# Layer-0 attention: the first two query projections moved ahead of the fourth batch's latents, head weights loaded ahead of the smaller constants, the second rotary pair held back

### What does this kernel compute?

```python
q = _rmsnorm(x @ Wqa, q_a_ln_w) @ Wqb            # 192 latents, 16 heads of 128 + 64
q_nope, q_pe = q[..., :128], q[..., 128:]
ckv = x @ Wkva
compressed_kv, k_pe = ckv[..., :64], ckv[..., 64:]
kv = _rmsnorm(compressed_kv, kv_a_ln_w) @ Wkvb   # folded into the query and output weights here
q_pe = q_pe * cos + _rotate_half(q_pe) * sin
k_pe = k_pe * cos + _rotate_half(k_pe) * sin
attn = softmax(mask(einsum(query, key) * scale)); out = einsum(attn, v) @ Wo
```

### What was edited?

The loads are put in another order: two batches of x, the rotary tables and the identity, the other two batches, the head weights, and then the mask, the block of ones, the norm weights and the query tables. ScalarE waits for all nine constants before its first use of a norm weight. VectorE rotates batch 0's keys before it scales the folded query weights. TensorE projects heads 0 and 1 between the latents of batches 2 and 3, and ScalarE copies them out before it takes batch 3's latents. VectorE's 16-bit copies of the values come before the low parts of batch 3's latents. GpSimd starts pair 1 only after VectorE has rotated pair 0 (`s_rope_first` 3). The prologue's tiles lie in another order in SBUF.

```diff
-            for b in range(B):
+            def xt(b):
                 sp.dma_start(xraw[:, :, bass.ts(b, S)], ...).then_inc(s_x[b], 16)
-            for t, n in ((ident, "ident"), (maskf, "mask"), (blockonesf, "blockones"), (qln, "qln"), (kvln, "kvln"),
-                         (cosk, "cosk"), (sink, "sink")):
+
+            xt(0)
+            xt(1)
+            for t, n in ((cosk, "cosk"), (sink, "sink"), (ident, "ident")):
+                sp.dma_start(t[:], ins[n]).then_inc(s_const, 16)
+            xt(2)
+            xt(3)
+            head_w0(0)
+            for t, n in ((maskf, "mask"), (blockonesf, "blockones"), (qln, "qln"), (kvln, "kvln")):
                 sp.dma_start(t[:], ins[n]).then_inc(s_const, 16)
             sp.dma_start(cosq[64:128, :], ins["cosq"]).then_inc(s_const, 16)
             sp.dma_start(sinq[64:128, :], ins["sinq"]).then_inc(s_const, 16)
-            head_w0(0)
...
                 if pair >= 2:
                     pool.wait_ge(a0.projlo, pair)
+                else:
+                    pool.wait_ge(s_rope_first, 3)
...
             latents(2)
-            latents(3)
...
+            pe.wait_ge(s_lo_ev, 3 * NT)
+            pe.wait_ge(s_ltl, 3)
+            project0(0)
+            project0(1)
+            latents(3)
             pe.wait_ge(s_ltl, 3 * B)
             for n in SLOTS_0:
...
-                if head_at0(n) is not None:
+                if head_at0(n) is not None and head_at0(n) >= 2:
                     project0(head_at0(n))
...
             lora_copied(1)
+            act.wait_ge(s_const, 9 * 16)
             wvo_high(0, 6)
...
             latents_high(2)
-            latents_high(3)
...
+            project_copy0(0)
+            project_copy0(1)
+            latents_high(3)
             for n in SLOTS_0:
...
+            keys_rotated(0)
             wq_folded(0, 7)
-            keys_rotated(0)
...
             latents_low(2)
-            latents_low(3)
             dve.wait_ge(s_kn, B)
             nc.vector.tensor_copy(ch[:], kn[:, :, 0:KVL]).then_inc(s_c16, 1)
             dve.wait_ge(s_c16, 1)
             nc.vector.tensor_tensor(cl[:], kn[:, :, 0:KVL], ch[:], ALU.subtract).then_inc(s_c16, 1)
+            latents_low(3)
```

More of the change, by code:

```diff
@@ L269, in build @@
         kn = sb("pro", "kn", [P, NT, P], F32)
[L270 to L275, removed]
+        qn = sb("pro", "qn", [P, NT, 256], F32)
         lora = sb("pro", "lora", [P, NT, LORA], F32)
-        qn = sb("pro", "qn", [P, NT, 256], F32)
         squares = sb("pro", "squares", [P, 256], F32)
@@ L281, in build @@
         ropet = sb("pro", "ropet", [P, 2, TB, 32], F32)
+        maskf = sb("pro", "maskf", [P, P], F32)
+        blockonesf = sb("pro", "blockonesf", [P, P], F32)
+        xraw = sb("pro", "xraw", [P, NC, NT * P], F32)
+        lraw = sb("pro", "lraw", [P, NC, LORA], F32)
+        lh = sb("pro", "lh", [P, NC, LORA], F32R)
+        ll = sb("pro", "ll", [P, NC, LORA], F32R)
         where["ff"] = top
```

### Where does the old version spend its time?

How to read it: one execution, slowest core, us unless ns; L and a number is a source line. 1 busy time by engine, 2 the same in 40 slices (tenths; PEclk the granted TensorE clock), 3 DMA queues, 4 the chain that set the end, 5 groups by cost and what they waited for, 6 DMA issues and landing times.

```text
span 1421.9 us, 28588 instructions
## 1 busy us (share of the span) xinstructions
PE 1294.7 (91%) x10154; PEld 1087.0 (76%) x10154; DVE 997.4 (70%) x1915; ACT 880.4 (62%) x2349; POOL 738.0 (52%) x901
## 2 busy tenths in 40 slices
PE   5668999999999997996999999999999999987995
PEld 4557887887888885665888888988888888875663
DVE  3646666666666685675788877887877878876665
ACT  4446665665666674564666767666766766676554
POOL 1186876786687732455354434444443444443665
PEclk8889999999999999998999999999999999999998
DMA  9011110201101102001000200001000000000000
GB/s 318 15 45 27 58 46 16 67 17 38 24 16 46 24 2 82 1 1 49 1 1 1 72 1 1 2 34 39 2 1 1 24 1 2 1 1 1 16 16 30
DMA packets 15210, 40.50 MB, mean 28 GB/s; under 512 B 3040, under 2 KB 7648, under 8 KB 14048
## 3 DMA queue, kind: packets, MB, share of 16 engines
q1 hardware_dynamic: 15072, 38.69, 8.8%
HBM read 28.20 MB, written 2.10 MB: 21 GB/s over the span
## 4 chain that ended last, share of the span: by engine, by line
PE 78%; DVE 8%; ACT 6%; issue 5%; POOL 2%; SPq 1%; DMA 1%; ACTq 0%; DVEq 0%; POOLq 0%
PE ps L917 68%; PE ps L1022 5%; PE ps L1133 2%; PE ps L1158 2%; ACT y L487 1%; PE ps L1044 1%; DVE fhf L715 1%; DVE ft L709 1%; POOL fhl L527 1%; DVE bnst L476 1%; DMA rawpe<-in_w0pe 1%; ACT fhh L622 1%; DVE p L1700 1%; ACT fsig L654 0%; DVE y L688 0%
## 5 line engine op out<-in xcount | busy, mean ns | idle before, releaser
L1549 DVE TENSOR_TENSOR pTl<-ps,pTh 128x1024 f16<-128x1024 f32 (+3 forms) x128 | 105.3, 823 | 127.5 <-ACT pTh L1282 127.5
L527 POOL TENSOR_TENSOR fhl<-fhf,fhh 128x512 fp32r<-128x512 f32 x64 | 81.5, 1275 | 138.0 <-ACT fhh L622 137.9
L834 POOL TENSOR_TENSOR swp<-swp,sinq 64x1024 f32<-64x1024 f32 x31 | 76.6, 2472 | 117.3 <-DMA swp<-qf 117.2
L1264 ACT ACTIVATE E<-ps,negm 128x512 f32<-128x512 f32 (+3 forms) x256 | 132.2, 527 | 3.2 <-DVE negm L1543 3.0
L1344 ACT ACTIVATE E<-ps,negm 128x128 f32<-128x128 f32 (+3 forms) x256 | 132.6, 531 | 0.0
L1282 ACT ACTIVATE pTh<-ps 128x1024 f16<-128x1024 f32 (+3 forms) x128 | 90.0, 703 | 62.5 <-PE ps L1022 60.5
L1543 DVE TENSOR_REDUCE negm<-ps 128x2 f32<-128x1024 f32 (+3 forms) x128 | 104.8, 818 | 23.3 <-PE ps L917 20.5
L917 PE MATMUL ps<-mask,identb 128*128 128x128 bf16 x512 | 118.1, 231 | 0.0
L874 POOL TENSOR_TENSOR rfin<-oss,rl 128x2 f32<-128x2 f32 x64 | 14.3, 224 | 194.9 <-ACT osq L1377 194.9
L1686 DVE TENSOR_REDUCE negm<-ps 128x2 f32<-128x256 f32 (+3 forms) x128 | 104.7, 818 | 14.5 <-PE ps L917 14.1
L917 PE MATMUL ps<-kTh,qh 128*128 128x256 f32 (+2 forms) x256 | 103.1, 403 | 11.1 <-ACT qf L1274 9.9
(11 more groups left out here) (247 smaller groups left out, 5101.6 us busy)
## 6 DMA issues: line engine op xcount, KB each, us to landing
swp<-qf SPq DMA_DIRECT2D x64, 128.0 KB, 2.3
wraw<-in_ffn SPq DMA_DIRECT2D x8, 768.0 KB, 4.5
raw<-in_w1qkv SPq DMA_DIRECT2D x4, 1024.0 KB, 4.8
rawabs<-in_ffn_abs SPq DMA_DIRECT2D x3, 1024.0 KB, 14.7
xraw<-in_xT SPq DMA_DIRECT2D x4, 512.0 KB, 7.9
rawqn<-in_w0qn SPq DMA_DIRECT2D x4, 512.0 KB, 4.9
rawo<-in_w0o SPq DMA_DIRECT2D x4, 512.0 KB, 5.9
y<-in_x SPq DMA_DIRECT2D x1, 2048.0 KB, 12.7
```

The source lines that it names most:

```text
L527: nc.gpsimd.tensor_tensor(fhl[:, e], fhf[:, e % 2], r(fhh[:, e]), ALU.subtract).then_inc(f.hl, 1)
L834: nc.gpsimd.tensor_tensor(swp[64:128, w], swp[64:128, w], sinq[64:128, :].unsqueeze(1).broadcast_to([64, 2, S]), ALU.mult).then_inc(s_rope ...
L1264: last = nc.scalar.activation(E0[:, n % 2, j, 0:kw(i)], o[:, 0:kw(i)], ACT.Exp, bias=negm[:, n % 4, j:j + 1], accum_out=lsum[:, n % 8, j:j ...
L1549: nc.vector.tensor_tensor(pTl0[:, n % 3, :, 0:width], o[:, :, 0:width], pTh0[:, n % 3, :, 0:width], ALU.subtract).then_inc(a0.tpl, 1)
```

### How fast was the old version?

| what | value |
|---|---|
| median of 3 runs | 1427.57 us (1425.63 to 1427.85) |
| the profiled execution | 1423.75 us, its span 1421.9 us |
| TensorE matmul busy | 1294.7 us, 91% of the span |
| VectorE, ScalarE, GpSimd busy | 70%, 62%, 52% |
| chain that ended last, by engine | PE 78%; DVE 8%; ACT 6%; issue 5% |
| TensorE busy in 50 to 60, 70 to 80 and 80 to 90 us | 3.46, 2.79 and 9.31 us of 10 |
| granted TensorE clock in those stretches | 0.64, 0.66, 0.65 |

### Did it help?

The edit saved 0.66% of the run time.

| | kernel before | changed kernel |
|---|---|---|
| median | 1427.71 us (1425.63 to 1428.71) | 1418.98 us (1414.80 to 1419.49) |
| ratio of the runs, 95% interval | 1 | 0.9934 [0.9912, 0.9956] |
| profiled execution | 1423.75 us, span 1421.9 us | 1414.80 us, span 1413.0 us |

The account below looks back on a forecast made before the run. Chains of small steps bound the kernel ahead of 90 us, TensorE behind it. Unit 1's 3.3 us and the loads' 2 us made 5.3 us, so 1422.3 us, between 1418.3 and 1426.8.

Parts of the forecast that it names:

- That TensorE carries a gain at the start to the end: Behind 90 us TensorE is busy nearly all the time, so a gain at the start of the attention is kept.
- The loads: In the prologue, the last head weight lands 2 to 3 us sooner than 20.45 us; ScalarE keeps about 2 us.
- The early projections: Ahead of the attention, heads 0 and 1 project from about 50 us; unit 1 starts at 80.1, not 83.44: 3.3 us.
- Pair 1 as what bounds unit 1: Unit 1 waits for head 6's copy, that for GpSimd's pair 1: about 10.9 us undisturbed, ending near 79.5 us.
- The hold-back of pair 1 until VectorE has rotated pair 0: In pair 0's rotation, VectorE's add takes near 1.2 instead of 3.26 us, since GpSimd's pair 1 is held back.
- The way to the other side: First units: TensorE idle at lower clock, pair 1 later; 3 us lost, no loads gain, about 1430 us; slower 0.06.

### Why the forecast had the direction and not the size

The main cause of the outcome is the early projection of heads 0 and 1: with the loads left in their old order the rest of the change still took 0.9957 of the time before, 6.1 us of the 9.4 us that the ratio of the whole change stands for. The loads alone took 0.9977, 3.3 us. The traces bear it out: from the latents of all four batches to unit 1's scores it took 24.4 to 26.1 us in three kernels without the early projections and 19.2 to 19.7 us in four with them.

In the two profiled executions the 8.9 us read: weights landed 2.6 us sooner; 2.2 us by TensorE's clock while it folded the weights and computed batch 1; 0.4 us in batch 3's latents; 5.5 us from the latents to unit 1; 1.8 us given back by head 10. The loads' two terms come to 4.7 us there, and with the loads alone to 3.3 us by time. The clock's part differs from one execution to the next: beyond the landing batch 3 gained between -0.2 and 3.6 us in the five traces with the new order of loads.

- That TensorE carries a gain at the start to the end: right. The lead at 107 us, 8.8 us, is the difference of the spans, 8.9 us.
- The loads, forecast at 2 us: too small. The landing was estimated right (2 to 3 us; 2.6 us), and I then took some off for ScalarE, which was wrong: ScalarE began its last copy of batch 1 at 26.87 instead of 31.56 us and kept all of the 4.7 us to batch 3. What was left out is that a shorter wait can leave TensorE at the higher clock. With 6.13 us of waiting the sixteen small products that fold the key weights took 3.68 us, with 2.95 us 2.00 us; and with the wait in the kernel before filled by matmuls that nobody reads, and no load moved, they took 2.00 us too, and batch 3 came 4.0 us sooner for it. The clock's part is not there in every execution: with the loads alone the sixteen products took 3.68 us after a wait of 3.26 us. The Trainium skill, "TensorE: Matmul & The Clock Gate", section on the HAM clock gate, says of the rise from the lower to the higher clock that its point is run-variable. The traces show the like for the fall: 2.00, 2.38 and 3.68 us for the same products after waits of 2.95, 2.97 and 3.26 us.
- The early projections, forecast at 3.3 us: this is the step that failed most (3.3 us against 6.1 us by time, interval 4.1 to 8.3). The forecast let the two projections begin at about 50 us, with the 4.43 us that they had taken before, and so kept VectorE at batch 3 until 60.5 us; heads 2 and 3 would then start 1.8 us later than the latents of before stood (58.7 us), and pair 1's swap was forecast for 68.6 us. That delay did not come: GpSimd began pair 1 at 61.4 us, which is 66.2 us without the 4.7 us that the loads gave. The projections ran at the higher clock, from 43.7 to 46.3 us, inside a wait of 3.8 us that TensorE had there anyway; batch 3's transposes began at 47.6 us, as soon as its values were normalized, and took 1.5 instead of 2.4 us at the higher clock; VectorE's copies of the values, now ahead of the low parts, held these up by 0.6 us. Batch 3's latents stood 7.7 us after the normalizing began, where it was 8.1 us before. From these latents to unit 1 the forecast was right (19.6 us forecast, 19.3 measured). In the trace the step is worth 5.5 us, and 5.9 us with batch 3's latents, instead of 3.3.
- Pair 1 as what bounds unit 1: right. Cutting 2.05 us from GpSimd's work on pair 1 moved unit 1 by 2.05 us. Its length was forecast at 10.9 us and measured at 10.7. In the kernel before, though, TensorE's projection of head 6 ended 1.1 us after pair 1 and was what unit 1 waited for; the forecast's 3.3 us hold this 1.1 us without naming it.
- The hold-back of pair 1 until VectorE has rotated pair 0, as the reason for the quick add: wrong. Without it the add took the same 1.22 us, and the time stayed (0.9938 against 0.9934). Pair 0 is simply done before pair 1's swap lands, 57.2 against 61.3 us, because its projections come earlier.
- The way to the other side, the lower clock through the first units: it happens, and 1.8 us of the lead of 10.6 us are lost there in the trace, where 3 us were feared. Keeping TensorE at work in 6.0 of the 7.9 us of the wait ahead of unit 1 changed nothing that could be measured (0.9936 against 0.9934), so the idle time named there is not shown to be its cause, and the cause stays open.

### What carries over to other kernels?

Work that needs only early data can be put into a wait that the engine has anyway; check first that it fits at either clock, and whether it delays what the wait was for, for that decides between gain and exchange. Here 2.6 us of work met a wait of 3.8 us; the 4.4 us that the same work had taken before, mostly at the lower clock, would not have fitted. When a chain is shortened, follow the second one that ends next to it: here unit 0 came 15.4 us sooner (61.84 instead of 77.21 us), and unit 1, bound to GpSimd, 10.6. And price a wait of TensorE with the clock behind it, as a chance and not as a constant.

### What did the runs show of the hardware?

The same loads in the same order landed up to 2.0 us apart: the last head weight of the old order came at 20.45, 19.46 and 19.71 us, that of the new one at 17.89, 17.99, 18.50, 17.49 and 16.46 us.

In the kernel before, VectorE's add on pair 0 starts at 69.43 us, 0.16 us after GpSimd's first product, and ends at 72.69 us: 1.1 us after that product's end at 71.61 us, about its own length. It waits out the other's instruction instead of running slower beside it. Which of the two starts first decides who waits: with the loads alone in the new order VectorE's add began 0.24 us ahead of GpSimd's product, and there it was the product that took 3.19 instead of 2.34 us, while the add took 1.22 us:

```profile
66.57 1.22 DVE L1591 TENSOR_TENSOR qf<-qf,swp 64x1024 f32<-64x1024 f32 x1
```

```profile
66.81 3.19 POOL L840 TENSOR_TENSOR swp<-swp,sinq 64x1024 f32<-64x1024 f32 x1 [19.75 <-DMA swp<-qf]
```

The Trainium skill, "SBUF — State Buffer", section on the two separate sides, calls the pair of ports that the two engines share an exclusive lock, held for a whole instruction; the trace agrees, with those 3.26 us against 1.22 us alone.
